# Five new engine orders for a four-layer graph network, and a score pass that holds its own wait

## The chip, the cores and the metric

The kernel runs on the 8 cores of one Trainium2 chip. Each core computes two of the 16 graphs on its own; nothing passes between cores. The time is device microseconds of the slowest core. A core has TensorE (matrix products and transposes; PE in the profile), VectorE (DVE), ScalarE (ACT), GpSimd (POOL) and SyncE (SP), which here issues the DMAs. Each engine runs its own instruction stream in order, and they meet at semaphores.

## The reference, cut to what matters

x is 16 x 512 x 256 (float32), adj is 16 x 512 x 512 (0 or 1). Four layers follow each other, each on h = relu(layernorm(x)), with its result added to x:

```python
h = jnp.maximum(_layernorm(x), 0.0); x = x + gat0(h, adj)      # one head over 512 keys, leaky relu, masked softmax, elu
h = jnp.maximum(_layernorm(x), 0.0); x = x + mha1(h, adj)      # 8 heads of 32: q k^T, masked softmax, times v, relu, Wo
h = jnp.maximum(_layernorm(x), 0.0); x = x + gat2(h, adj)      # 8 heads: e = leaky(s_i + s_j), masked softmax, elu
h = jnp.maximum(_layernorm(x), 0.0); x = x + mha3(h, adj)      # as 1, then gate = sigmoid([c, x] Wg + bg)
# with, in layers 1 and 3:
scores = jnp.where(mask, jnp.einsum('bhnd,bhmd->bhnm', q, k) / sqrt_dk, -jnp.inf)
out = jnp.einsum('bhnm,bhmd->bhnd', softmax(scores), v)
```

## The kernel before

A core works on 2 graphs and 4 layers, 8 "visits" v: layer v // 2 of graph v % 2. The two graphs are half a phase apart, so that one graph's attention lies beside the other's other layers. All work is cut into steps, and a step is written kind:numbers, the first number being v. `TABLES` (line 44) holds, for each of the five engines, the order of its steps. An engine walks its table and emits for each step its own part; a step that it has no part in emits nothing there. What a step waits for is found from the steps' places in the tables (`COUNT`, `done`), so a new table changes the order of the instructions and the values that the waits compare with, and nothing else. The rings follow the tables too: three PSUM banks for products of scores (`SCORE_BANKS`), two for transposes (`TRANS_BANKS`), two for everything else (`MISC`), and 7 SBUF buffers for probabilities (`RING`).

The kinds that are spoken of below:

- stats:v, norm:v: mean and variance of x on VectorE, the power -0.5 on GpSimd, and the normalized tiles (line 887) on VectorE. ht:v.j: the transposes of h on TensorE, moved out with a relu by ScalarE.
- mask:g.j, maskt:g.j: the mask of graph g from the adjacency (VectorE); its transposes (TensorE), moved by VectorE.
- e:v.t (layer 0): a masked row of scores on VectorE, the exponential on ScalarE. The leaky relu is on the engine that `LEAKS` names: d VectorE (two more instructions, lines 918 and 924), a ScalarE. s2:v gives the row that all e of a visit need, v0:v.t the values.
- qk:v.b.w (layers 1 and 3): four heads of q (w = 0) or k (w = 1). ScalarE writes the high part of the product, VectorE the rest (line 892), and twelve DMAs of SyncE stack both for exact products. vp:v.j: two tiles of values.
- sc:v.n: one head's scores of 128 rows: the product (TensorE, line 1222), the score pass (VectorE, line 933: mask, scale and row maximum in one instruction) and the exponential (ScalarE, line 777). Visits 2, 3, 6 and 7 have 32 each.
- tr:v.n: the four transposes of one sc's or e's probabilities (line 1229). `MOVERS` names the engine that moves them out of PSUM: a ScalarE (line 786), d VectorE (line 464).
- pv:v.q: a quarter of probabilities times values (line 1256); ri, rb, no: the reciprocal sums, their spread over GpSimd, TensorE and ScalarE, and the normalized output on VectorE; nh is no for one half of the last four heads of visit 7. y:v.j: the output product of layer 1.
- rows, cols, rs, rt, xp, xa, xb, ms, bc, pc, z2 (layer 2): the factors of the scores, split into three bf16 parts (xp, xa, xb), masked sums (ms), the edges of one head (bc: four VectorE instructions, line 1014) and their products (pc: 48 matmuls, then ScalarE and four GpSimd instructions). z2:v needs every pc of its visit.
- elu, elu2: the end of layers 0 and 2 on VectorE (lines 1035 and 1041) with an exponential on ScalarE.
- ga, gate, cn, ch, xh (layer 3): the gate's products (ga: its part that doesn't need the last heads), the transposes of the attention's result, and xh:v.j, in which GpSimd adds the relu of the normalized tiles to x (lines 652 and 654). bias:0: GpSimd's split of the gate's bias.

The score pass waits for two things: the transposes that last read its buffer (`probs_free`, line 432) and its product. In the kernel before both stand on one semaphore increment of VectorE (line 932), and the pass behind it carries no wait. Of the waits that stand directly before an instruction the first one is carried by the instruction itself, and the others by an instruction of the sequencer ahead of it. A transpose's move on VectorE has one wait, its own.

Of the kernel before, what the change touches and what calls it, by code (L numbers as in the profile page):

```python
# [1371 lines left out]
```

How the kernel before makes its waits and increments, by code:

```python
        def split_free(eng, step):  # L425
            last = previous(*step[1:3])
            if last is not None:
                for head in range(4):
                    eng.wait_ge(stacked[last[1]][head], stacks(last[0]))
# [1 line left out]
        def probs_free(eng, step):  # L432
            last = back(step, SCORES, RING)
            if last is not None:
                eng.wait_ge(S["probst_made"], done("probst_made", ("tr",) + last[1:]))
# [1 line left out]
        def edges_free(eng, step):  # L438
            last = back(step, BCS, EDGE_BUFS)
            if last is not None:
                eng.wait_ge(S["pc_made"], done("pc_made", ("pc",) + last[1:]))
# [1 line left out]
        def move_probs_t(eng, by, step, copy):  # L444
            _, v, n = step
            bank = ptrans[turn(step, TRANS_BANKS) % 2]
            eng.wait_ge(S["probst_made"], done("probst_made", step))
            if layer(v) == 0:
                k = turn(step, TR0)
                if k >= 2:
                    eng.wait_ge(S["out0_made"], done("out0_made", ("pv0",) + TR0[k - 2][1:]))
                return copy(probs0_t[:, k % 2, :, :], bank[:, :].rearrange("p (c q) -> p c q", c=NT))
            _, t, head = unpack(n)
            quarter = quarter_of(step)
            if step == tiles_moved(by, quarter)[0]:
                if quarter >= 2:
                    eng.wait_ge(S["out_made"], done("out_made", QUARTERS[quarter - 2]))
                else:
                    eng.wait_ge(S["mask_ready"], done("mask_ready", *tiles("mask", quarter)))
```

## Time and profile before

| what | value |
|---|---|
| time, median of 3 runs | 312.63 us (312.52 to 312.87) |
| the profiled execution | 312.48 us |
| its span on the slowest core | 310.6 us (308.0 to 310.6 over the cores) |
| TensorE busy | 292.5 us, 94% |
| VectorE busy | 254.4 us, 82% |
| ScalarE busy | 217.8 us, 70% |
| GpSimd busy | 81.4 us, 26% |

A busy share is the time in which the engine had an instruction, over the span. Matmuls overlap, so that TensorE's share isn't its share of peak. The chain that ended last is TensorE to 61% and VectorE to 12%.

### The profile page before, as it was taken

How to read it: one execution, taken by the hardware profiler on the slowest of the kernel's cores; microseconds unless marked ns; L12 is line 12 of the kernel's file. 1: busy time of each engine (PE TensorE's matmuls, PEld its weight loads, DVE VectorE, ACT ScalarE, POOL GpSimd, SP SyncE). 2: the span in 40 equal slices, each digit the busy share in tenths (PEclk: the TensorE clock that was granted, in tenths of full speed). 3: DMA queues.
4: the chain of work that ended last, by engine and by line, in shares of the span. 5: the costliest groups of instructions: out<-in, count | busy, mean ns of one | idle time of the engine just before them, and what ended most of it. 6: DMA issues, size and time to landing. Idle time of an engine off the chain costs nothing.

```text
span 310.6 us, 7469 instructions; the slowest of 8 cores (308.0 to 310.6 us)
## 1 busy us (share of the span) xinstructions
PE 292.5 (94%) x2652; PEld 223.4 (72%) x2652; DVE 254.4 (82%) x630; ACT 217.8 (70%) x515; POOL 81.4 (26%) x138
## 2 busy tenths in 40 slices
...
GB/s 162 308 272 39 1 2 186 36 185 1 144 64 1 80 194 0 2 2 5 1 2 35 170 0 3 0 132 75 5 0 3 47 155 2 140 65 1 2 68 70
DMA packets 14938, 20.68 MB, mean 67 GB/s; under 512 B 2355, under 2 KB 7734, under 8 KB 14902
## 3 DMA queue, kind: packets, MB, share of 16 engines
...
q8 instruction: 22, 0.36, 0.5%
q14 instruction: 14, 0.11, 0.2%
...
## 4 chain that ended last, share of the span: by engine, by line
PE 61%; DVE 12%; issue 4%; ACT 3%; DMA 2%; SPq 1%; POOL 1%; DVEq 0%; POOLq 0%; ACTq 0%
PE ptrans L1229 15%; PE pscore L1222 9%; PE pmisc L1192 7%; PE ptrans L1333 7%; PE pout L1256 7%; DVE probs L933 4%; PE pmisc L1316 3%; PE pmisc L1184 2%; PE pscore L1307 2%; PE pmisc L1307 2%; PE pmisc L1147 2%; DMA stack<-split 2%; DVE vx L994 2%; ACT probs L777 1%; PE pmisc L1270 1%
## 5 line engine op out<-in xcount | busy, mean ns | idle before, releaser
L933 DVE CUSTOM_DVE_ANT_0 probs<-pscore,mask 128x512 f32<-128x512 f32 x128 | 84.8, 685 | 22.8 <-issue 15.9
L777 ACT ACTIVATE probs<-probs,shift 128x512 f32<-128x512 f32 x128 | 91.2, 715 | 13.7 <-DVE shift L933 13.4
L1229 PE MATMUL ptrans<-ident,probs 128*128 128x128 f32 x544 | 78.8, 274 | 4.0 <-ACT probs_t L786 2.5
L1229 PEld LDWEIGHTS ptrans<-ident,probs 128*128 128x128 f32 x544 | 63.7, 140 | 20.5 <-issue 7.8
L786 ACT ACTIVATE probs_t<-ptrans 128x512 f32<-128x512 f32 x91 | 52.4, 591 | 13.6 <-PE ptrans L1229 12.5
L1222 PE MATMUL pscore<-stack 96*128 96x512 f32 x128 | 56.9, 485 | 4.8 <-DVE shift L933 3.4
L1014 DVE SCALAR_TENSOR_TENSOR edges<-pscore,steep_sj,edge_t 128x512 bf16<-128x512 f32 x60 | 40.1, 741 | 0.7 <-PE pscore L1323 0.5
L1222 PEld LDWEIGHTS pscore<-stack 96*128 96x128 f32 x128 | 22.9, 190 | 14.2 <-issue 6.3
L647 POOL COPY rb<-rinv 128x512 f32<-128x512 f32 x8 | 5.2, 652 | 100.1 <-DVE rinv L947 100.1
L579 POOL TENSOR_TENSOR rstd<-vare,power 128x4 f32<-128x4 f32 x8 | 8.6, 1079 | 78.5 <-DVE vare L882 78.5
L1256 PE MATMUL pout<-probs_t,val 128*32 128x256 f32 x480 | 28.8, 382 | 0.2 <-issue 0.2
L464 DVE COPY probs_t<-ptrans 128x512 f32<-128x512 f32 x37 | 25.1, 686 | 3.5 <-PE ptrans L1229 3.3
L1333 PEld LDWEIGHTS ptrans<-part,edges 128*128 128x128 bf16 x768 | 24.4, 97 | 1.9 <-DVE edges L1014 0.7
L1333 PE MATMUL ptrans<-part,edges 128*128 128x66 bf16 x768 | 25.5, 193 | 0.0
L777 ACT ACTIVATION_READ_ACCUMULATOR probs<-probs,shift 128x1 f32 x128 | 24.5, 192 | 0.0
L1256 PEld LDWEIGHTS pout<-probs_t,val 128*32 128x32 f32 x480 | 14.4, 109 | 10.7 <-issue 2.7
L698 ACT ACTIVATE ht<-pmisc 128x512 f32<-128x512 f32 x16 | 9.2, 594 | 14.3 <-PE pmisc L1147 14.3
L713 ACT ACTIVATE split<-pmisc 128x512 fp32r<-128x512 f32 x16 | 9.4, 593 | 10.8 <-PE pmisc L1192 8.9
L874 DVE BATCH_NORM_STATS2 bn<-x 128x6 f32<-128x256 f32 x32 | 11.3, 412 | 6.1 <-DMA x<-in_x 6.1
L1184 PE MATMUL pmisc<-w_v,ht 128*128 128x256 f32 x64 | 15.1, 381 | 0.6 <-DVE edge_t L864 0.6
L1237 PE MATMUL pmisc<-val,vx 128*128 128x256 f32 x64 | 15.1, 381 | 0.0
L1192 PE MATMUL pmisc<-ht,w_qk 128*128 128x512 f32 x32 | 15.0, 595 | 0.0
(156 smaller groups left out, 470.5 us busy)
## 6 DMA issues: line engine op xcount, KB each, us to landing
...
```

What stands on the lines that cost most here:

```text
L464: return copy(dst, bank[:, :].rearrange("p (c q) -> p c q", c=NT))
L777: sc.activation(buf[:, :], buf[:, :], ACT.Exp, scale=-1.0, bias=shift[g][:, step[2]:step[2] + 1], accum_out=sums[g][:, b, t, head:head + 1 ...
L786: move_probs_t(act, "act", step, lambda o, i: sc.activation(o, i, ACT.Copy))\
L933: vec.tensor_tensor_reduce(out=probs[turn(step, SCORES) % RING][:, :], in0=pscore[turn(step, SCORE_BANKS) % 3][:, :], in1=mask[g][:, t, :] ...
L1014: ins = vec.scalar_tensor_tensor(out=dst[:, t, :], in0=row[:, :], scalar=steep_sj[g][:, t, h:h + 1], in1=edge_t[g][:, t, :], op0=ALU.is_lt ...
L1184: last = mm(bank[:, D * k:D * k + D], hts[:, c, P * t:P * t + P], wv[:, c, :], start=c == 0, stop=c == DC - 1)
L1192: last = mm(bank[:, :], wp[:, c, P * b:P * b + P], hts[:, c, :], start=c == 0, stop=c == DC - 1)
L1222: mm(score_bank(step)[:, :], stack[b][:, 0, head, P * t:P * t + P], stack[b][:, 1, head, :], start=True, stop=True).then_inc(S["scores_mad ...
L1229: last = nc.tensor.transpose(dst[:, P * c:P * c + P], src[:, P * c:P * c + P], ident[:, :])
L1237: last = mm(bank[:, 0:D], src[:, c, :], val[g][:, c, 0:D], start=c == 0, stop=c == NT - 1)
L1256: last = mm(bank[32 * head:32 * head + 32, 2 * P * half:2 * P * (half + 1)], val[g][:, c, col:col + DK], src[:, head, c, :], start=c == 0, ...
L1333: last = mm(dst[:, 2 * XW * t:2 * XW * (t + 1)], src[:, c, P * t:P * t + P], part3[k][:, c, h, :], start=n == 0, stop=n == 3 * NT - 1)
```

## The change

All five tables, `MOVERS` and `LEAKS` are replaced, and the score pass waits in another form. SyncE's table is the same, and so is the set of steps of each engine that do anything. Of the 128 probability tiles of layers 1 and 3 VectorE moves 34 where it moved 37, and ScalarE 94 where it moved 91. Of the orders the diff is cut to the places that matter below.

```diff
 "pe"
-w0:0 ht:0.0 ht:0.1 v0:0.2 v0:0.3 v0:0.1 v0:0.0 s2:0 ht:1.0 ht:1.1 v0:1.3 v0:1.2 v0:1.0 tr:0.1 v0:1.1 tr:0.0 s2:1
+w0:0 ht:0.0 ht:0.1 v0:0.3 v0:0.0 v0:0.1 s2:0 v0:0.2 ht:1.0 ht:1.1 v0:1.3 v0:1.2 tr:0.1 v0:1.0 v0:1.1 tr:0.0 pv0:0.1
...
-qk:2.0.0 qk:2.0.1 pv0:1.3 vp:2.0 vp:2.1 sc:2.1 sc:2.9 sc:2.0 sc:2.8 sc:2.2 tr:2.1 sc:2.3 qk:2.1.0 sc:2.4 tr:2.9
+qk:2.0.0 qk:2.0.1 pv0:1.3 vp:2.1 vp:2.0 maskt:0.0 sc:2.1 sc:2.9 sc:2.8 qk:2.1.0 sc:2.2 tr:2.1 sc:2.3 sc:2.11 sc:2.4
...
-sc:3.15 tr:3.2 ht:4.0 ht:4.1 sc:3.9 tr:3.7 rows:4 vp:4.0 sc:3.11 tr:3.6 cols:4 vp:4.1 sc:3.17 maskt:0.1 tr:3.15
-sc:3.18 tr:3.13 vp:3.1 tr:3.10 vp:3.0 sc:3.16 sc:3.12 sc:3.20 tr:3.9 sc:3.22 tr:3.14 pv:3.0 tr:3.11 sc:3.21 bc:4.0
+ht:4.0 sc:3.15 sc:3.6 ht:4.1 sc:3.10 rows:4 vp:4.1 sc:3.11 tr:3.6 cols:4 vp:4.0 sc:3.14 sc:3.17 tr:3.13 tr:3.9
+maskt:0.1 sc:3.20 tr:3.15 vp:3.1 sc:3.21 tr:3.14 sc:3.18 vp:3.0 maskt:1.0 sc:3.12 tr:3.10 tr:3.11 sc:3.16 sc:3.22
...
-tr:6.3 tr:6.5 sc:6.10 tr:6.8 tr:6.9 sc:6.13 pv:6.0 bc:5.1 bc:5.2 bc:5.3 pc:5.0 ms:5.3 ms:5.0 sc:6.16 ms:5.1 ms:5.2
+sc:6.12 qk:6.1.1 tr:6.9 sc:6.14 sc:6.15 pv:6.0 bc:5.1 bc:5.3 bc:5.2 pc:5.0 ms:5.2 ms:5.3 ms:5.0 pc:5.1 bc:5.4 ms:5.1
+sc:6.18 sc:6.16 tr:6.8 pc:5.3 bc:5.5 tr:6.14 sc:6.25 bc:5.6 tr:6.12 pc:5.2 tr:6.10 sc:6.19 pc:5.4 pc:5.5 bc:5.7
...
-pc:5.5 sc:6.24 tr:6.14 sc:6.25 pc:5.7 sc:6.17 sc:6.20 sc:6.21 tr:6.18 tr:6.16 sc:6.19 tr:6.17 rb:6.0 tr:6.20 pv:6.1
-sc:6.23 tr:6.22 tr:6.24 sc:6.28 sc:6.29 tr:6.25 tr:6.21 sc:6.27 tr:6.19 tr:6.23 sc:6.26 ht:7.0 ht:7.1 sc:6.31
+tr:6.15 pc:5.6 tr:6.13 sc:6.17 sc:6.21 tr:6.18 sc:6.24 pc:5.7 sc:6.20 sc:6.22 tr:6.16 tr:6.25 sc:6.23 sc:6.31 pv:6.1
+tr:6.22 tr:6.19 tr:6.24 sc:6.26 rb:6.0 tr:6.17 sc:6.29 tr:6.21 tr:6.23 sc:6.27 tr:6.20 sc:6.30 ht:7.0 ht:7.1 tr:6.26
...
-rb:7.0 tr:7.29 sc:7.31 tr:7.25 sc:7.26 sc:7.28 tr:7.30 tr:7.27 pv:7.2 tr:7.24 tr:7.28 ga:7.0 tr:7.26 tr:7.31 cn:7.0
-rb:7.1 pv:7.3 ch:7.0 gate:7.0 ga:7.1 ch:7.1 gate:7.1
+tr:7.18 sc:7.28 cn:7.0 sc:7.31 tr:7.27 tr:7.29 pv:7.2 tr:7.30 tr:7.25 ga:7.0 tr:7.26 rb:7.1 tr:7.24 ga:7.1 tr:7.28
+tr:7.31 gate:7.0 ch:7.0 pv:7.3 ch:7.1 gate:7.1
 "dve"
-tr:2.5 stats:0 norm:0 tr:2.13 w0:0 tr:0.0 stats:1 tr:7.29 tr:7.17 norm:1 tr:6.17 mask:0.0 tr:3.18 e:0.1 e:0.0
+tr:7.16 stats:0 norm:0 tr:7.29 w0:0 stats:1 mask:0.0 norm:1 e:0.1 e:0.0 pv0:0.1 mask:0.1 mask:1.0 e:0.2 pv0:0.0
...
-sc:3.14 rows:4 sc:3.11 rs:4 tr:2.19 tr:3.6 rt:4 sc:3.17 xp:4 maskt:0.1 sc:3.18 tr:3.15 tr:3.0 tr:3.10 xa:4.3 xa:4.0
+rt:4 sc:3.14 tr:2.5 tr:3.13 sc:3.17 sc:3.20 maskt:0.1 xp:4 sc:3.21 sc:3.18 xa:4.2 xa:4.0 xa:4.1 tr:3.1 tr:3.14
+xa:4.3 maskt:1.0 tr:3.31 tr:3.27 sc:3.12 sc:3.16 tr:3.22 sc:3.22 ri:3.0 bc:4.0 tr:7.12 tr:2.30 sc:3.19 bc:4.1 bc:4.2
...
-ri:6.0 sc:6.24 sc:6.25 sc:6.17 tr:3.2 sc:6.20 sc:6.21 sc:6.19 z2:5 elu:5.0 elu:5.1 elu2:5.0 elu2:5.1 stats:7 tr:3.1
-sc:6.23 sc:6.28 norm:7 sc:6.29 sc:6.26 sc:6.31 tr:6.23 sc:6.27 tr:2.18 qk:7.0.0 no:6.0 sc:6.30 qk:7.0.1 sc:7.1
+sc:6.25 bc:5.6 sc:6.19 bc:5.7 tr:3.2 sc:6.17 tr:6.10 sc:6.21 sc:6.24 tr:1.1 sc:6.20 sc:6.22 sc:6.23 ri:6.0 z2:5
+elu:5.0 tr:3.9 elu:5.1 elu2:5.0 elu2:5.1 stats:7 sc:6.31 tr:3.8 sc:6.26 norm:7 sc:6.29 sc:6.27 sc:6.28 no:6.0
 "pool"
-stats:0 stats:1 stats:2 bias:0 stats:3 rb:2.0 rb:2.1 stats:4 rs:4 rt:4 xp:4 xb:4.3 xb:4.0 xb:4.2 xb:4.1 rb:3.0
-pc:4.0 pc:4.1 pc:4.3 pc:4.2 pc:4.4 pc:4.5 pc:4.6 pc:4.7 stats:6 rb:3.1 stats:5 rs:5 rt:5 xp:5 xb:5.0 xb:5.1 xb:5.2
-xb:5.3 xh:6.1 pc:5.0 pc:5.1 pc:5.2 pc:5.3 pc:5.4 pc:5.6 pc:5.5 pc:5.7 rb:6.0 xh:6.0 stats:7 rb:6.1 xh:7.1 rb:7.0
-rb:7.1 xh:7.0
+stats:0 stats:1 stats:2 stats:3 bias:0 rb:2.0 rb:2.1 stats:4 rs:4 rt:4 xp:4 xb:4.2 xb:4.0 xb:4.1 xb:4.3 rb:3.0
+pc:4.0 pc:4.1 pc:4.3 pc:4.2 pc:4.4 pc:4.5 pc:4.6 pc:4.7 stats:6 xh:6.1 rb:3.1 xh:6.0 stats:5 rs:5 rt:5 xp:5 xb:5.0
+xb:5.1 xb:5.2 xb:5.3 pc:5.0 pc:5.1 pc:5.3 pc:5.2 pc:5.4 pc:5.5 pc:5.6 pc:5.7 rb:6.0 stats:7 xh:7.0 rb:6.1 rb:7.0
+xh:7.1 rb:7.1
 MOVERS
-    0: "addd",
+    0: "dadd",
     1: "aaad",
-    2: "aadddaadaadadaddadaadaadaaddddaa",
-    3: "aaaaaaddaadaaaaadaaaaaaaadaadada",
-    6: "aaaaaaaaaaaaaaaaaaaaaaadaadaaaaa",
-    7: "dadaadaaaaddadadaaddaadaaaaddaad",
+    2: "daaddaadaaaadaddadaadadaadadddaa",
+    3: "aaaadaaaaaaaaddaaaaaaaaaadaadada",
+    6: "adaaaaaaaaaaaaaaaaaaaaaaaaaaadaa",
+    7: "ddaaaddaaaadadadaaddaaaaaaaddaad",
-LEAKS = {0: "daaa", 1: "adaa"}
+LEAKS = {0: "daaa", 1: "aaaa"}
 the score pass, VectorE
-                    probs_free(dve, step)
                     t = unpack(step[2])[1]
                     dve.wait_ge(S["scores_made"], done("scores_made", step))
-                    dve.sem_inc(carried, 1)
+                    probs_free(dve, step)
                     vec.tensor_tensor_reduce(out=probs[turn(step, SCORES) % RING][:, :],
```

After it the product's wait is the first one ahead of the pass, so the pass carries it, and the wait for the buffer stands on a sequencer instruction ahead.

## Rows read from the trace of the kernel before

**Rows 1.** The page: an engine's busy us, share of the span, instructions.
```profile
PE 292.5 (94%) x2652; PEld 223.4 (72%) x2652; DVE 254.4 (82%) x630; ACT 217.8 (70%) x515; POOL 81.4 (26%) x138
```

**Rows 2.** Stretches: start:end, length; busy us (instructions) of PE, PEld, DVE, ACT, POOL; clock, DMA.
```profile
105.00:161.00 56.00, 53.18 (x718) 42.30 (x716) 53.53 (x112) 44.26 (x108) 26.08 (x47) 1.00 0.17 40
179.00:228.00 49.00, 46.16 (x603) 35.91 (x603) 46.00 (x92) 35.35 (x89) 27.28 (x48) 1.00 0.16 34
228.00:238.00 10.00, 7.68 (x73) 5.69 (x74) 9.70 (x26) 7.99 (x19) 4.25 (x4) 1.00 0.00 0
238.00:306.00 68.00, 67.93 (x515) 51.81 (x513) 46.30 (x114) 48.16 (x115) 8.09 (x7) 0.97 0.26 59
```

**Rows 3.** Waits, whole span: who, line, for what; us in total, times, longest.
```profile
DVE probs L933 <- issue: 15.9, 16, 3.7
DVE probs L933 <- PE pscore L1222: 2.9, 5, 1.2
```

**Rows 4.** Timeline, TensorE and VectorE, 96 to 107: start, us, instruction [idle before <-releaser].
```profile
96.71 0.58 PE L1222 MATMUL pscore<-stack 96*128 96x512 f32 x1
97.47 0.69 DVE L933 CUSTOM_DVE_ANT_0 probs<-pscore,mask 128x512 f32<-128x512 f32 x1 [1.47 <-issue]
106.10 0.60 PE L1229 MATMUL ptrans<-ident,probs 128*128 128x128 f32 x4
106.73 0.69 DVE L464 COPY probs_t<-ptrans 128x512 f32<-128x512 f32 x1 [0.49 <-PE ptrans L1229]
```

**Rows 5.** Timeline, 15 to 41: norm:1, e:1.1's leaky step, norm:2, ht:2.0.
```profile
15.53 1.38 DVE L887 TENSOR_SCALAR hn<-x,mv,rstd 128x256 f32<-128x256 f32 x4 [1.24 <-POOL rstd L579]
...
30.47 0.48 DVE L918 TENSOR_SCALAR probs<-probs,val 128x512 f32<-128x512 f32 x1
...
31.05 0.69 DVE L924 SCALAR_TENSOR_TENSOR probs<-probs 128x512 f32<-128x512 f32 x1
...
38.27 1.82 DVE L887 TENSOR_SCALAR hn<-x,mv,rstd 128x256 f32<-128x256 f32 x4 [0.51 <-POOL rstd L579]
40.15 0.33 PE L1147 MATMUL pmisc<-ident,hn 128*128 128x128 f32 x1 [0.36 <-DVE hn L887]
```

**Rows 6.** Timeline of TensorE at 52 us; then the chain that ended last (start, us, what).
```profile
51.88 0.51 PE L1222 MATMUL pscore<-stack 96*128 96x512 f32 x1 [0.75 <-DVE shift L933]
...
53.73 1.72 PE pmisc L1192 x4
61.37 0.45 PE pmisc L1215 x8
79.01 0.44 PE ptrans L1229 x4
88.57 0.70 PE pscore L1222 x3
```

**Rows 7.** Timelines at 114 and 156 us; between them xa, grouped by line.
```profile
114.29 2.75 DVE L994 TENSOR_TENSOR vx<-val,fa 128x256 f32<-128x256 f32 x4
L999 DVE TENSOR_TENSOR vx<-vx,part 128x528 f32<-128x528 f32 x8 | 7.4, 948 | 0.0
155.89 1.11 PE L1229 MATMUL ptrans<-ident,probs 128*128 128x128 f32 x8 [1.30 <-ACT probs_t L786]
```

**Rows 8.** Timelines of VectorE, GpSimd and TensorE, 229 to 237: elu, xh:6.0, sc:6.27.
```profile
230.17 2.28 DVE L1035 SCALAR_TENSOR_TENSOR x<-hn,x 128x512 f32<-128x512 f32 x2
232.38 1.28 DVE L1041 SCALAR_TENSOR_TENSOR x<-ez,x 128x512 f32<-128x512 f32 x2
229.99 1.31 POOL L654 TENSOR_TENSOR x<-ez,x 128x512 f32<-128x512 f32 x1
236.47 0.50 PE L1222 MATMUL pscore<-stack 96*128 96x512 f32 x1 [1.97 <-DVE shift L933]
```

**Rows 9.** Timeline of VectorE at 302 us: nh:7.1.
```profile
301.62 0.42 DVE L967 TENSOR_TENSOR ot<-pscore,rb 128x256 f32<-128x256 f32 x1
```

**Rows 10.** Cores: us from the first to the last instruction, mean granted TensorE clock.
```profile
core 1: 308.0 us, clock 1.000
```

More of the change, by code:

```diff
@@ new lines @@
+bc:4.6 bc:4.5 tr:3.12 pc:4.2 pc:4.4 bc:4.7 rb:3.0 tr:3.21 pc:4.5 pc:4.6 tr:3.18 sc:3.27 sc:3.23 tr:3.16 sc:3.29
+pc:4.7 sc:3.31 sc:3.24 sc:3.25 tr:3.22 tr:3.19 sc:3.26 pv:3.1 tr:3.23 tr:3.27 tr:3.31 sc:3.28 tr:3.24 sc:3.30
+tr:3.29 tr:3.26 pv:3.2 tr:3.25 tr:3.30 ht:6.0 ht:6.1 tr:3.28 qk:6.0.0 qk:6.0.1 rb:3.1 pv:3.3 y:3.0 sc:6.1 sc:6.0
+y:3.1 vp:6.0 tr:6.0 sc:6.2 sc:6.4 maskt:1.1 sc:6.11 tr:6.1 sc:6.6 tr:6.4 ht:5.0 sc:6.3 ht:5.1 rows:5 vp:5.0 sc:6.9
+sc:6.5 cols:5 sc:6.7 vp:5.1 tr:6.3 sc:6.8 tr:6.6 bc:5.0 vp:6.1 tr:6.11 tr:6.2 qk:6.1.0 sc:6.10 tr:6.7 tr:6.5 sc:6.13
@@ L104 @@
+sc:7.18 sc:7.25 tr:7.23 sc:7.29 tr:7.22 sc:7.26 gate:6.1 bc:4.4 tr:7.29 sc:7.30 sc:7.24 sc:7.28 sc:7.31 tr:7.30
+tr:7.25 rb:7.1 tr:7.24 tr:7.26 gate:7.0 bc:5.7 gate:7.1
 """,
     "dve": """
-tr:2.5 stats:0 norm:0 tr:2.13 w0:0 tr:0.0 stats:1 tr:7.29 tr:7.17 norm:1 tr:6.17 mask:0.0 tr:3.18 e:0.1 e:0.0
-mask:0.1 e:0.2 pv0:0.1 tr:0.1 mask:1.0 mask:1.1 e:0.3 tr:7.30 e:1.0 tr:0.2 tr:6.5 pv0:0.0 e:1.2 pv0:0.3 pv0:0.2
-tr:0.3 e:1.1 tr:7.8 elu:0.0 pv0:1.0 elu2:0.0 elu:0.1 elu2:0.1 stats:2 pv0:1.1 pv0:1.2 e:1.3 norm:2 elu:1.0 ad:0
@@ L109 @@
-pv0:1.3 tr:1.3 qk:2.0.0 tr:3.31 tr:6.18 qk:2.0.1 elu2:1.0 elu:1.1 elu2:1.1 stats:3 tr:6.24 sc:2.1 sc:2.9 sc:2.0
-sc:2.2 tr:1.2 sc:2.3 tr:1.0 sc:2.8 tr:3.4 norm:3 sc:2.4 sc:2.11 tr:2.2 sc:2.7 qk:2.1.0 sc:2.14 qk:2.1.1 tr:2.3
-sc:2.6 tr:6.16 tr:3.19 sc:2.5 maskt:0.0 sc:2.13 tr:2.7 tr:2.4 sc:2.15 sc:2.12 sc:2.17 sc:2.10 wa:0 tr:3.8 tr:7.16
-tr:2.14 sc:2.18 sc:2.16 sc:2.20 sc:2.21 tr:7.25 tr:2.15 sc:2.25 tr:7.23 tr:2.12 tr:2.10 sc:2.22 tr:7.12 sc:2.19
-tr:2.17 ri:2.0 tr:6.4 qk:3.0.0 tr:6.31 sc:2.27 qk:3.0.1 tr:2.20 tr:6.11 tr:7.24 sc:2.23 sc:2.26 no:2.0 sc:2.24
```

124 lines of the change are left out of this document (61 added, 63 removed).

## The prediction

> **What bounds the kernel now.** I read the page's busy shares first, then the stretches between stage boundaries, then the waits, and last the timelines around each gap. TensorE is busy 94% of the span, VectorE 82% [rows 1]. The stretches tell more. In 105 to 161 us (layer 2 of graph 0) VectorE works 53.5 of 56 us, in 179 to 228 (layer 2 of graph 1) 46.0 of 49: both engines are full and VectorE has 3 us left. In 228 to 238 TensorE works 7.7 of 10 us while VectorE works 9.7: that is one serial chain. In 238 to 306 TensorE is never idle, and its granted clock is 0.97 [rows 2]. So from 39 to 105 and after 238 only less idle time of TensorE pays; in the two layer-2 stretches only less VectorE time ahead of z2 pays; at the boundaries the length of the chain pays. The amount of arithmetic stays (three transposes' moves pass from VectorE to ScalarE), so I add up what each boundary gains or loses.
>
> The profiled execution took 312.48 us for a span of 310.6; the median of the three runs is 312.63, so 0.15 us is added at the end.
>
> **1. The wait of the score pass.** VectorE's score pass idled 16 times for "issue" (15.9 us) and 5 times for the product (2.9 us) [rows 3]. "Issue" here is a wait carried by the semaphore increment ahead of it, which the profile can't name. In one such case the product ended at 96.71 + 0.58 = 97.29 and the pass began at 97.47, 0.18 us later; a transpose's move, whose wait is its own, began 0.03 us after its transposes (106.10 + 0.60 = 106.70, then 106.73) [rows 4]. So the new form saves about 0.14 us each time that the product is last: 21 x 0.14 = 2.9 us of VectorE's time. Most of the 21 lie where TensorE is the bound, and there VectorE's lateness is hidden by the next transposes. Six or so lie in the full stretches or in front of a stage's end. I take 0.9 us; the ends are 0 and 2.9. The wait for the buffer (the transposes of seven passes before) stands alone ahead of it, and keeps its 0.18 us. Queued behind it is the same work as before.
>
> By the Trainium skill ("VectorE: DVE Perf Modes", The DRAIN you can't avoid) eight copies take as long with a semaphore after each as with one: "the semaphore costs nothing extra here". Read as a rule for waits this would make the edit worth 0 and the forecast 0.9 us higher; the two pairs of rows say that where the wait stands does cost time.
>
> **2. Start to the first transposes of layer 1 (38.8 us).** Four things change. mask:0.0 goes ahead of norm:1, into the 1.24 us in which VectorE idles for GpSimd's power [rows 5], if its adjacency has landed; that hides some 0.6 us. e:1.1's leaky step passes to ScalarE, which removes the instructions of 0.48 and 0.69 us from VectorE, 1.0 us with their overlap. s2:0 comes one value tile earlier on TensorE, so the score rows are there sooner. GpSimd's bias work leaves norm:2's side: norm:2 took 1.82 us beside the bias instructions, against 1.38 for the norm of graph 1, and TensorE idled 0.36 us for its last tile at 40.15, with smaller waits ahead of it [rows 5]. Between 23 and 38 TensorE ran without idle time, so it can only gain its own head start (about 0.8) and the stall at norm:2 (about 1.0). I take 1.7 us; ends 0.4 and 2.4, since ScalarE takes 0.7 us more work for e:1.1.
>
> **3. First products of layer 1 (52 us).** Before, three products fill the three banks while VectorE is in stats:3, and TensorE idles 0.75 us, then 0.20. The new order puts maskt:0.0 (0.45 us) ahead of the products and qk:2.1.0 (1.72 us) ahead of the fourth [rows 6]. That covers the wait. But VectorE's own queue is as long as before and meets the rest of the queue sooner. I take 0.7; ends 0 and 1.2.
>
> **4. Layer 2 of graph 0 (105 to 161 us).** maskt:0.1 now precedes xp:4 (2.75 us [rows 7]), so vp:3.0 no longer waits behind it. Against that maskt:1.0 (0.6 us) comes into the full stretch, and the new move tr:3.14 stands on VectorE behind maskt:0.1, xp:4, two score passes and three xa (0.95 us each [rows 7]): from sc:3.20 on 0.6 + 2.75 + 1.2 + 2.85 + 0.6 = 8.0 us. TensorE has, ahead of tr:3.11, which needs that bank, two vp (1.72 each, as qk), three groups of transposes (0.44), three products (0.70 together) and a maskt (0.45) [rows 6]: 5.9 us. Cost: from 0 to 2.0, and I take 0.4, since VectorE's total is nearly the same. At z2:4 TensorE stalled 1.30 us for ScalarE's moves [rows 7]; one score pass less lies between z2:4 and norm:6, and maskt:1.0 is gone from there: gain 0.4; ends -1.0 and 1.9. The two cancel.
>
> **5. Layer 2 of graph 1 (179 to 228 us).** sc:6.16 waited for the stack's DMA. The new order puts sc:6.18 and sc:6.16 behind two more ms and one pc, which covers it. But VectorE is the bound, and it gets three steps more before z2:5: maskt:1.1, the move of tr:6.1, and sc:6.23, some 0.6 us each (1.28 us for two such passes [rows 8]), 1.8 us in all. It had 3.0 us idle, of which denser spacing of the xa steps and the gone DMA wait can return half. Cost 0.7; ends 0 and 1.9.
>
> **6. The chain z2:5 to ht:7.0 (228 to 238 us).** GpSimd's xh:6.0 ran beside this chain. Beside its second half (x<-ez,x at 229.99, 1.31 us) VectorE's two relu-and-add steps took 2.28 us, where the two adds after them took 1.28 [rows 8]. The new order runs both xh:6 at graph 0's stage end (about 162 to 169 us), next to steps that read PSUM. So 1.0 us leaves the chain, and z2:5 may start 0.3 us sooner after pc:5.7. All of this is on the path: TensorE idled 1.97 us for the score bank at 236.47 [rows 8], and after 238 it is never idle. I take 1.2; ends 0.3 and 1.4.
>
> The Trainium skill ("SBUF — State Buffer", Who interferes with whom) says that a VectorE instruction with two SBUF inputs contends with a GpSimd instruction that reads SBUF, and one with at most one SBUF input outside the two-port modes does not. By this the new place of xh beside qk:6.0.0 and the score passes is free; by the row of norm:2 beside the bias, VectorE could lose up to 0.44 us there, in idle time of its own.
>
> **7. The end.** ga:7.1 now runs before pv:7.3, so nothing covers nh:7.1. Its 0.42 us [rows 9] and two hand-overs stand bare between pv:7.3 and ch:7.1, where before TensorE was busy to the end. Cost 0.6; ends 0.3 and 1.0.
>
> **Sum.** -0.9 - 1.7 - 0.7 - 0 + 0.7 - 1.2 + 0.6 = -3.2 us. 312.48 - 3.2 = 309.3; with 0.15 for the median, 309.4 us.
>
> **Rivals.**
> - *VectorE swallows the early gains.* With VectorE full from 105 to 228, only what shortens its queue counts, and items 2 and 3 come back as idle time of VectorE at layer 2. For: rows 2. Against: the stage boundaries are chains that start earlier when the stage before ends earlier. Then 1.2 + 0.9 - 0.6 - 0.7 = 0.8 and a third of items 2 and 3 remain: 312.6 - 1.6 = 311.0.
> - *The clock holds.* Core 6 fell below the full 2.4 GHz once TensorE had idled near 236, core 1 did not: 308.0 us at clock 1.000 [rows 10] against core 6's 310.6. A clock of 0.97 over 68 us [rows 2] would be 2.0 us if all of it scaled; I take 1.2, since a part fell into waits. If the shorter chain spares all cores the fall: 309.4 - 1.2 = 308.2. Against: the idle time is now one piece, at sc:6.27, which waits for sc:6.31 behind stats:7; by my count it is 2.7 us, longer than the 1.97 before.
> - *Slower: VectorE's queue in layer 2 is the wrong way round.* Place: tr:3.11 behind tr:3.14's move, and z2:5 behind three more passes. Price: 2.0 + 1.9 in place of 0.4 + 0.7, 2.8 us more, and a second fall of the clock at 118 us, 1.2 us more: 309.4 + 4.0 = 313.4. It decides from 3.2 us of such loss on. For: the counts in items 4 and 5. Against: three moves less on VectorE, 1.8 us over the run, and shorter waits.
> - *No net effect*: the orders trade stall for stall, 312.3.
>
> **Numbers.** Chances: forecast 0.50, swallowed 0.17, clock holds 0.15, slower 0.10, no net effect 0.08. About 0.2% (0.6 us) is what a measurement of this kernel tells from no change. Faster than 312.0: the forecast, the clock case and most of the swallowed one, 0.79; within: 0.10; slower: 0.11. The range that leaves out 2 in 10 is 306.9 to 312.4; its low end takes the clock case with items 1 and 3 at their better ends.
>
> **What would show it.** Of item 1: no "issue" wait ahead of the score pass, late products met after 0.04 us. Of 2: ht:2.0 at 37 us, norm:2 1.38 us long. Of 3: no idle time of TensorE near 50. Of 4: idle time ahead of tr:3.11. Of 5: VectorE from norm:5 to z2:5 in 50 us (49.3 before). Of 6: the two relu steps 1.3 us long, ht:7.0 under 9 us after z2:5. Of 7: 0.6 us idle ahead of ch:7.1. The forecast is wrong if layer 1 gives back the start's gain, or if a single wait of over 2 us stands on TensorE in 110 to 130.

## The result, and the profile after

| | before | after |
|---|---|---|
| time, median of 6 runs | 312.87 us (312.52 to 313.37) | 307.11 us (306.75 to 307.42) |
| the profiled execution | 312.48 us | 306.9 us |
| its span: slowest core; all cores | 310.6; 308.0 to 310.6 us | 305.0; 304.0 to 305.0 us |
| VectorE busy | 254.4 us | 246.0 us |

The ratio is 0.982, with a 95% interval of 0.980 to 0.984: 5.8 us less. The forecast was 309.4 us, 3.2 us less. The sign is right and the time is inside the range, but 2.6 us of the gain was not in the sum. One of the six runs of after took 339.65 us with the cores of one die at a lower clock throughout; it counts in the median here (307.05 us without it), and such runs are left out of the range and of every figure below.

The page of the kernel after, busy time by engine (answers [rows 1]) and two of its groups (idle time before them, behind the last bar). The change moved every line below 931 up by one, so L932 is the score pass and L1221 its product.

```profile
PE 289.8 (95%) x2652; PEld 220.8 (72%) x2652; DVE 246.0 (81%) x625; ACT 219.2 (72%) x519; POOL 79.2 (26%) x138
...
L932 DVE CUSTOM_DVE_ANT_0 probs<-pscore,mask 128x512 f32<-128x512 f32 x128 | 83.3, 684 | 11.1 <-PE pscore L1221 8.9
L1228 PE MATMUL ptrans<-ident,probs 128*128 128x128 f32 x544 | 79.0, 275 | 4.7 <-ACT probs_t L786 4.1
```

Stretches of the kernel after with the same lengths as in [rows 2], the last one two us shorter, at the same stages:

```profile
102.00:158.00 56.00, 53.83 (x725) 43.40 (x723) 51.92 (x114) 44.27 (x107) 24.98 (x47) 1.00 0.17 40
175.00:224.00 49.00, 47.54 (x619) 36.86 (x622) 47.22 (x97) 36.43 (x90) 23.68 (x44) 1.00 0.16 34
224.00:234.00 10.00, 7.55 (x70) 5.09 (x62) 9.24 (x27) 9.27 (x22) 2.43 (x4) 1.00 0.00 0
234.00:300.00 66.00, 65.36 (x511) 49.54 (x511) 43.12 (x109) 47.55 (x114) 7.70 (x7) 1.00 0.25 57
```

The reader is to see the third number from the right in the last row, the granted clock: 1.00, where the row of before that answers to it has 0.97. VectorE still fills the two layer-2 stretches. The two profiles are of different cores, core 6 before and core 1 after, and that matters. Cores of after, span and mean granted clock:

```profile
core 0: 304.0 us, clock 1.000
core 1: 305.0 us, clock 1.000
core 2: 304.3 us, clock 0.990
core 3: 304.2 us, clock 0.997
core 4: 304.8 us, clock 0.990
```

and of before (core 1 stands in [rows 10]):

```profile
core 0: 309.2 us, clock 0.992
core 4: 309.7 us, clock 0.993
core 6: 310.6 us, clock 0.993
core 7: 308.1 us, clock 0.998
```

In before, the two cores whose clock held took 308.0 and 308.1 us and the others 309.2 to 310.6. In after, cores 2 and 4 lost as much clock and yet took no longer than the rest. So the gain is 3.0 and 3.6 us on cores 1 and 7, near the 3.2 of the sum, and 4.6 to 6.6 us on the other six. The time is that of the slowest core.

Where the clock fell: stretches of 4 us of before, core 6, ahead of and behind the wait at 236 us of [rows 8]; then of after, core 2 (columns as in [rows 2]).

```profile
234.00:238.00 4.00, 2.03 (x15) 1.56 (x14) 3.80 (x16) 2.39 (x5) 1.04 (x1) 1.00 0.00 0
238.00:242.00 4.00, 4.00 (x13) 2.92 (x12) 3.02 (x10) 1.68 (x3) 0.00 (x0) 0.57 0.02 6
242.00:246.00 4.00, 4.00 (x18) 2.57 (x17) 2.46 (x7) 3.26 (x8) 0.00 (x0) 1.00 0.00 0
```

```profile
226.00:230.00 4.00, 2.38 (x18) 1.81 (x17) 3.87 (x9) 3.90 (x10) 0.00 (x0) 0.98 0.00 0
230.00:234.00 4.00, 4.00 (x21) 3.55 (x20) 3.92 (x16) 2.61 (x7) 1.67 (x2) 0.59 0.01 2
234.00:238.00 4.00, 4.00 (x16) 2.10 (x14) 2.96 (x8) 3.24 (x7) 2.12 (x2) 1.00 0.00 0
```

Core 6 of before had TensorE at work for 2.03 of 4 us, and then ran near the lower level of 1.2 GHz just where the serial chain was over and TensorE's queue was full (4.00 of 4, with 13 instructions). On core 2 of after the fall comes 8 us earlier, 4 of them because the whole stage is that much ahead, and so it lies where VectorE (3.92 of 4) still works on the chain. There it cost little: from norm:5 (174 us) to the end cores 2 and 4 took 130.1 us and the other six 129.7 to 129.9. In before the four cores that fell here took 130.8 to 131.7 us for the same way, and the other four 129.4 to 130.8. In before, cores 2, 4, 5 and 6 fell between 236 and 242 us, and cores 0 and 3 between 155 and 164 us, behind the 1.30 us of [rows 7]; 1 and 7 fell nowhere before their last product. So every fall in before stood behind one of the two stage ends.

### The profile page after: what moved, and what is told of

Its sections match the earlier page's. It is cut to its first block, busy times and chain, and to the rows that moved or that the text cites. A ratio compares the mean times of both kernels' runs of the same rounds, so it can differ in the third digit from the quotient of the medians.

```text
span 305.0 us, 7467 instructions; the slowest of 8 cores (304.0 to 305.0 us)
## 1 busy us (share of the span) xinstructions
PE 289.8 (95%) x2652; PEld 220.8 (72%) x2652; DVE 246.0 (81%) x625; ACT 219.2 (72%) x519; POOL 79.2 (26%) x138
## 4 chain that ended last, share of the span: by engine, by line
PE 69%; DVE 14%; POOL 6%; issue 5%; ACT 4%; DMA 1%; SPq 0%; POOLq 0%; DVEq 0%; ACTq 0%
PE ptrans L1228 15%; PE pout L1255 8%; PE pmisc L1191 7%; PE pscore L1221 7%; PE pmisc L1236 5%; PE pmisc L1315 3%; PE pmisc L1146 3%; DVE edges L1013 3%; PE pmisc L1183 3%; PE ptrans L1332 3%; PE pmisc L1159 2%; PE pmisc L1269 2%; DVE probs L932 2%; PE pscore L1306 2%; PE pmisc L1306 2%
## 5 line engine op out<-in xcount | busy, mean ns | idle before, releaser
L932 DVE CUSTOM_DVE_ANT_0 probs<-pscore,mask 128x512 f32<-128x512 f32 x128 | 83.3, 684 | 11.1 <-PE pscore L1221 8.9
L786 ACT ACTIVATE probs_t<-ptrans 128x512 f32<-128x512 f32 x94 | 54.3, 594 | 11.9 <-PE ptrans L1228 11.0
L1221 PE MATMUL pscore<-stack 96*128 96x512 f32 x128 | 53.9, 472 | 1.3 <-DVE shift L932 1.2
L464 DVE COPY probs_t<-ptrans 128x512 f32<-128x512 f32 x34 | 23.0, 686 | 10.4 <-PE ptrans L1228 10.1
L1221 PEld LDWEIGHTS pscore<-stack 96*128 96x128 f32 x128 | 22.0, 190 | 6.2 <-issue 2.8
L777 ACT ACTIVATION_READ_ACCUMULATOR probs<-probs,shift 128x1 f32 x128 | 25.2, 197 | 0.0
```

Source lines behind the costliest of these rows:

```text
L464: return copy(dst, bank[:, :].rearrange("p (c q) -> p c q", c=NT))
L777: sc.activation(buf[:, :], buf[:, :], ACT.Exp, scale=-1.0, bias=shift[g][:, step[2]:step[2] + 1], accum_out=sums[g][:, b, t, head:head + 1 ...
L786: move_probs_t(act, "act", step, lambda o, i: sc.activation(o, i, ACT.Copy))\
L932: vec.tensor_tensor_reduce(out=probs[turn(step, SCORES) % RING][:, :], in0=pscore[turn(step, SCORE_BANKS) % 3][:, :], in1=mask[g][:, t, :] ...
L1221: mm(score_bank(step)[:, :], stack[b][:, 0, head, P * t:P * t + P], stack[b][:, 1, head, :], start=True, stop=True).then_inc(S["scores_mad ...
```

## The experiments

Each run of each kernel gives span and mean granted clock of all eight cores. In the table a core is "at full clock" with a mean of 0.997 or more. It has "one fall" from 0.990 to 0.994 (core 6 of before, with its one fall, has 0.993), and more below. Between the two the mean doesn't decide, for the clock also falls behind TensorE's last product, where TensorE has no work left. Core 5 of after has 0.996 and no other fall than this one:

```profile
300.00:304.00 4.00, 0.00 (x0) 0.00 (x0) 1.79 (x5) 0.66 (x2) 0.00 (x0) 0.74 0.38 131
```

Two cores of before_maskt, though, have 0.995 with a fall at 156 us. The last column counts 0.994 and less. The cores between, and those below 0.990 (61 of 80 in front_before), are in neither column of spans; "one fall" has only two cores in before_fill and one in after_oldwait. Times and slowest cores are medians over the runs, the two columns of spans are medians over the cores, and the last is a mean. Ratios are to the runs of before made beside the kernel. These differed by up to 0.3 us in the column at full clock (308.1 beside before_wait, start_before, front_before and after_oldwait, 308.4 beside the others), so steps of 0.3 us between distant rows say nothing.

| kernel | time us | ratio (95%) | slowest core | at full clock | one fall | cores with falls, of 8 |
|---|---|---|---|---|---|---|
| before (68 runs) | 312.6 to 313.1 | 1 | 310.7 to 311.1 | 308.1 to 308.4 | 309.5 to 309.7 | 4.4 to 4.8 |
| before_wait | 312.07 | 0.998 (0.996 to 1.000) | 310.2 | 307.2 | 308.8 | 5.6 |
| before_xh | 310.99 | 0.994 (0.992 to 0.996) | 309.1 | 307.3 | 308.8 | 2.1 |
| before_maskt | 312.58 | 1.000 (0.997 to 1.002) | 310.7 | 307.6 | 308.9 | 6.5 |
| before_both | 311.31 | 0.995 (0.993 to 0.998) | 309.4 | 306.8 | 308.5 | 3.8 |
| before_fill | 311.94 | 0.996 (0.993 to 0.999) | 310.0 | 309.2 | 311.4 | 0.2 |
| mid_before | 310.68 | 0.993 (0.990 to 0.996) | 308.8 | 307.2 | 308.1 | 2.5 |
| start_before | 308.01 | 0.985 (0.983 to 0.988) | 306.1 | 305.8 | 305.8 | 2.3 |
| after_bias | 307.83 | 0.983 (0.978 to 0.987) | 306.0 | 305.5 | 305.6 | 1.7 |
| after_oldwait | 307.68 | 0.984 (0.981 to 0.986) | 305.7 | 304.9 | 304.7 | 0.2 |
| after_moves | 307.20 | 0.980 (0.976 to 0.984) | 305.3 | 304.5 | 304.9 | 0.8 |
| after_tail | 308.89 | 0.988 (0.984 to 0.991) | 307.0 | 306.3 | 306.7 | 2.8 |
| front_before | 314.09 | 1.005 (1.003 to 1.007) | 312.2 | none | 310.6 | 8.0 |
| after | 307.05 | 0.982 (0.980 to 0.984) | 305.2 | 304.4 | 304.8 | 1.4 |

In 67 of the 68 runs of before the slowest core was one with a mean of 0.995 or less, and in 1 of 5 runs of after.

**The wait alone, on the old orders and off the new ones**

```diff
 before_wait: the kernel before with
-                    probs_free(dve, step)
                     t = unpack(step[2])[1]
                     dve.wait_ge(S["scores_made"], done("scores_made", step))
-                    dve.sem_inc(carried, 1)
+                    probs_free(dve, step)
 after_oldwait: the kernel after with the reverse
```

> The old orders with the new form of the wait alone. My prediction gave this 0.9 us: 312.0 us where the kernel before takes 312.9. Rival 1: the late products lie where VectorE's lateness is hidden, no change, 312.9. Rival 2: the shorter wait is worth most of the 2.9 us that 21 late products add up to, and explains why the whole change gained 2.5 us more than I summed: 310.5 or less. In the profile: no issue waits ahead of the score pass, late products met after 0.04 us.

> The new orders with the old form of the wait. If the wait is worth 0.9 us on any order: 308.0 us where the changed kernel takes 307.1. If the new orders have put the late products where they cost nothing: 307.2. If the orders were chosen for the short wait and lean on it: 309 or more.

On the old orders the edit takes 0.9 us off a core at full clock (308.1 to 307.2), but only 0.6 us off the time, with an interval that reaches no change, while more cores fell (5.6 against 4.6 beside it). VectorE's waits, after_oldwait (first two) and after (last one):

```profile
DVE probs L933 <- issue: 7.9, 7, 5.1
DVE probs L933 <- PE pscore L1222: 3.4, 4, 1.4
```

```profile
DVE probs L932 <- PE pscore L1221: 8.9, 9, 5.0
```

The wait of the chip is named now and no "issue" is left. The new orders have 11 late products in place of the 21 of [rows 3], so there the edit has half as many places to pay at: 0.6 us between two medians (307.68 and 307.05) whose intervals overlap, and 0.5 us at full clock (304.9 and 304.4).

**The orders in parts.** start_before has layer 0 in the old orders and with the old leaky step, front_before everything up to rows:4 (105 us), mid_before everything up to qk:6.0.0 (163 us). All three have the new wait.

```diff
 start_before, front_before, mid_before: the kernel after with
-orders, MOVERS and LEAKS of after
+of each order the part up to ht:2.0 / rows:4 / qk:6.0.0 from before, the rest from after
```

> The new kernel with only layer 0 (all up to ht:2.0 and norm:2, with GpSimd's bias work beside norm:2 and the leaky step of e:1.1 on VectorE) in the old orders. The trace of the change shows 0.35 us gained at ht:2.0 (median of the cores) and 0.9 at norm:2: 307.5 to 308.0 us. Rival, item 2 of my prediction as it was sized (1.7 us): 308.8. No loss at all (TensorE's stream is full in 39 to 105 anyway): 307.1.

> The new kernel, but layers 0 and 1 of graph 0 and what lies beside them (all up to rows:4, about 105 us) in the old orders, movers and leaks. In the trace the changed kernel is 2.7 us ahead at stats:4. If the later stages start earlier by as much as this one ends earlier: 307.1 + 2.7 = 309.8 us. Rival (VectorE, full in layer 2, swallows the early gains): about 308.0. If my items 2 and 3 were right in size and the rest of the gain lies later: 309.5, but with only 1 us of it after 39 us.

> The kernel after, with all orders, movers and leaky steps of before up to the first qk step of graph 0's second part (qk:6.0.0, 163 us), and the new orders from there on. It separates the back half. By the forecast's items 5, 6 and 7 and a third of item 1 the back half is worth 0.7 - 1.2 + 0.6 - 0.3 = -0.2 us at full clock: cores without a fall 308.0 less, with the rest of item 1 in the front, 0.6, so 307.4. Clock theory: no costly fall near 236, falls near 157 on some cores: slowest core 308.7, time 310.8. Rival, the back half's orders hold half of the whole gain of 5.5 us at any clock: cores without a fall at 306.3, time 309.9.

At full clock mid_before (307.2) is the same as before_wait (307.2): the orders behind 163 us, items 5 to 7, are worth nothing there, or 0.3 us by the difference of the runs beside them. Yet the slowest core gains 1.4 us, from 310.2 to 308.8, and 2.5 cores fall in place of 5.6. start_before against after (305.8 and 304.4) makes layer 0 worth 1.4 us. What lies between, 307.2 to 305.8, is 1.4 us for layer 1 and for layer 2 of graph 0.

front_before says nothing about its parts, for the seam made a stall of its own. TensorE's timeline at the seam, core 6, and the stretches from there:

```profile
123.99 1.09 PE L1227 MATMUL ptrans<-ident,probs 128*128 128x128 f32 x4 [4.06 <-DVE probs_t L463]
```

```profile
120.00:124.00 4.00, 0.01 (x1) 0.04 (x1) 3.91 (x9) 1.96 (x4) 1.24 (x1) 0.79 0.00 0
124.00:128.00 4.00, 4.00 (x27) 2.21 (x31) 3.54 (x9) 3.75 (x9) 4.00 (x4) 0.50 0.00 0
128.00:132.00 4.00, 4.00 (x37) 2.53 (x30) 2.16 (x4) 1.36 (x3) 0.76 (x2) 0.86 0.02 4
```

A wait of 4.06 us, and then some 4 us at half clock, on all eight cores. It is the same picture as at 236 us, larger.

**The two stage ends.** xh is GpSimd's work that item 6 moved; maskt:1.0 stood between z2:4 and norm:6 in before.

```diff
 before_xh: the kernel before with, on GpSimd
-stats:6 rb:3.1 stats:5 ... xb:5.3 xh:6.1 pc:5.0 ... rb:6.0 xh:6.0 stats:7
+stats:6 xh:6.1 rb:3.1 xh:6.0 stats:5 ... xb:5.3 pc:5.0 ... rb:6.0 stats:7
 before_maskt: the kernel before with maskt:1.0 on TensorE behind pv:2.3, on VectorE behind no:2.1
-... tr:3.27 maskt:1.0 tr:3.26 ...   |  ... sc:3.28 maskt:1.0 norm:6 ...
+... pv:2.3 maskt:1.0 sc:3.8 ...     |  ... no:2.1 maskt:1.0 sc:3.8 ...
 before_both: both
```

> The kernel before, with only GpSimd's two head blocks xh:6.1 and xh:6.0 moved to the stage end of graph 0 (around rb:3.1). Item 6 of the prediction (two-input VectorE steps slow down beside GpSimd): the relu steps after z2:5 last 0.69 us each in place of 1.68 and 0.68, ht:7.0 follows z2:5 in under 9 us, and every core gains 1.0 us: 311.6 against 312.6. Clock theory (in before, TensorE's clock falls to half at one of two stage ends, near 157 and near 238 us, on six of eight cores, and that costs 1.3 to 2.5 us on these cores): the shorter wait at 236 takes the fall at 238 away from most cores, but the fall at 157 stays on some, so the slowest core gains 1.0 to 1.5 us: 311.3. Rival, that the chain is hidden: 312.5.

> The kernel before, with only the mask step maskt:1.0 moved from the stretch z2:4 to norm:6 to the end of layer 1 of graph 0, where VectorE has idle time. Theory that item 4 was mis-sized because a step between z2:4 and norm:6 stands on the path with its whole 0.6 us: norm:6 comes 8.5 us after z2:4 in place of 9.1, and 312.0 results. Forecast's own view of it (part of the 0.4 us of gain there): 312.3. Clock theory: also no core falls at 157 any more, and the slowest core is then one with the fall at 238, so the same 312.0; cores that fall at neither take 0.6 us less than 308.0. Rival, TensorE's wait for ScalarE's moves (1.30 us) sets the stage end and not VectorE: 312.6.

> The kernel before with both moves, the two xh:6 and maskt:1.0. If the two gains add and no more: 311.0. Clock theory: with both stage ends shorter, no or few cores fall to half clock, and the slowest core comes down to the level of the unfallen ones (308.0 less 1.6 = 306.4 us of span, so 308.5 to 309.5 of time) and the spread between the cores goes from 2.6 to about 1 us. If instead the falls stay with shorter waits: 311.0, spread as before.

VectorE's relu steps of before_xh, core 5 (2.28 us before [rows 8]):

```profile
228.16 1.29 DVE L1035 SCALAR_TENSOR_TENSOR x<-hn,x 128x512 f32<-128x512 f32 x2
```

before_xh takes 1.1 us off at full clock (308.4 to 307.3), as item 6 had it. The time falls by 1.9 us (0.6%, 0.4 to 0.8), and only 2.1 of 8 cores still fall, against 4.4: in its profiled run none near 236 and three at 155 to 161.

before_maskt is the miss that taught most. At full clock it gains 0.8 us, and so it does with one fall, but the time doesn't move. Its VectorE and TensorE at the stage end, core 7:

```profile
160.50 0.73 DVE L887 TENSOR_SCALAR hn<-x,mv,rstd 128x256 f32<-128x256 f32 x2 [0.54 <-POOL rstd L579]
```

```profile
156.10 1.11 PE L1229 MATMUL ptrans<-ident,probs 128*128 128x128 f32 x8 [1.73 <-ACT probs_t L786]
157.77 1.94 PE L1229 MATMUL ptrans<-ident,probs 128*128 128x128 f32 x8 [0.56 <-ACT probs_t L786]
```

On VectorE the step had covered GpSimd's power; on TensorE it had covered 0.45 us of the wait for ScalarE, which grew from 1.30 [rows 7] to 1.73 us. With the longer wait came more falls: 6.5 cores in 8 against 4.4, and in the profiled run six cores fell at this stage end. The transposes that ran into the fall took 1.94 us in place of 1.11. before_both has nearly the sum of both gains at full clock (306.8, 1.6 us less) and again more falls than before_xh (3.8 against 2.1), and its time is no better.

**More work for TensorE**

```diff
 before_fill: the kernel before with, on TensorE
-                    for k in range(2):
+                    for k in [0, 1] * (3 if step == ("maskt", 1, 0) else 1):
...
-                    mm(...)
+                    for _ in range(5 if step == ("sc", 6, 29) else 1): last = mm(...)
-... sc:6.28 sc:6.29 tr:6.25 tr:6.21 sc:6.27 ...
+... sc:6.28 tr:6.25 tr:6.21 sc:6.29 sc:6.27 ...
```

> The kernel before with more work for TensorE: the products of maskt:1.0 are made three times over and the one of sc:6.29 five times (same values into the same bank, ahead of the same signal), and sc:6.29 stands behind tr:6.21. That fills 0.9 of the 1.30 us in which TensorE waits at 155 us and 1.3 of the 1.97 us at 236 us; no order of another engine changes. Clock theory (the waits at the stage ends bring the falls to half clock, a fall costs the core 1.4 us, and the slowest of eight cores nearly always has one or two): cores without a fall stay at 308.2 us of span, the falls become rare (2 of 8 cores or fewer, against 5 of 8), the slowest core comes to 309.3 or less and the time to 311.3. Rival, the falls don't hang on these waits, or cost the slowest core nothing: 312.7, or above it by the added work.

TensorE of before_fill, core 2, at both stage ends; then its stretch behind the second:

```profile
153.01 1.50 PE L1215 MATMUL pmisc<-ident_b,mask 128*128 128x128 bf16 x24
155.38 1.11 PE L1231 MATMUL ptrans<-ident,probs 128*128 128x128 f32 x8 [0.42 <-ACT probs_t L786]
...
234.14 1.39 PE L1223 MATMUL pscore<-stack 96*128 96x512 f32 x5
236.42 0.50 PE L1223 MATMUL pscore<-stack 96*128 96x512 f32 x1 [0.89 <-DVE shift L933]
```

```profile
238.00:242.00 4.00, 4.00 (x16) 2.22 (x15) 3.41 (x10) 2.14 (x5) 0.00 (x0) 1.00 0.02 6
```

The waits are 0.42 and 0.89 us in place of 1.30 and 1.97, and falls are rare: 0.2 cores in 8 against 4.8. The added work isn't free, since a core at full clock takes 0.8 us more (309.2; the expectation had 0). All the same the slowest core takes 1.1 us less and the kernel is faster than before, by 0.4% (0.1 to 0.7). More products, no order of another engine changed, and a shorter time: this shows that the falls were part of the time, and that the two waits brought them. The expected 311.3 us is missed by 0.6, most of those 0.8.

**Item 2: the bias beside norm:2**

```diff
 after_bias: the kernel after with, on GpSimd
-stats:2 stats:3 bias:0
+stats:2 bias:0 stats:3
```

> The kernel after, with only GpSimd's bias step back between stats:2 and stats:3, as in before. Theory from the two traces (VectorE's norm:2 takes 1.83 and ad:0 2.92 us beside the bias, 1.38 and 1.51 us without it, and TensorE's ht:2.0 is held for norm:2 from 38.4 on): both rows go back to the longer values, qk:2.0.0 starts 1.0 us later, and the time is 0.9 us longer, 308.0. Rival, VectorE's slack behind norm:2 takes it up and only norm:2's own 0.44 us stays: 307.5.

VectorE's copies in ad:0 (scaled diagonals, 12 of 32x2 elements), grouped between 36 and 54 us, in after and then in after_bias:

```profile
L847 DVE COPY adiag<-a_cols 32x2 f32<-32x2 f32 x12 | 1.2, 154 | 0.0
```

```profile
L847 DVE COPY adiag<-a_cols 32x2 f32<-32x2 f32 x12 | 2.3, 243 | 0.0
L887 DVE TENSOR_SCALAR hn<-x,mv,rstd 128x256 f32<-128x256 f32 x4 | 1.8, 518 | 0.5 <-POOL rstd L579 0.5
```

Both slow forms come back with the bias, and so does a third: the relu step between them took 1.08 us (0.69 in after). Together they cost 1.1 us at full clock and 0.8 us of time, near the 0.9 of the theory. The copies were not all slowed: the median stayed at 154 ns, and the longest took 595. The Trainium skill ("SBUF — State Buffer", Who interferes with whom) lists copies and tensor-scalar steps among VectorE's instructions that can take the port pair shared with GpSimd. The rows agree: 243 against 154 ns in the mean, 518 against 411 ns. The rule for one SBUF input in the same section of the Trainium skill, by which the prediction called xh's new place free, holds too: VectorE's qk:6.0.0 step, at 162.94 us beside xh:6.0 (from 162.52), took 0.69 us as everywhere.

**Item 4: VectorE's moves**

```diff
 after_moves: the kernel after with tr:3.10 (behind xa:4.3) and tr:3.16 (behind sc:3.23) on VectorE
-    3: "aaaadaaaaaaaaddaaaaaaaaaadaadada",
+    3: "aaaadaaaaadaaddadaaaaaaaadaadada",
```

> The kernel after, with the moves of tr:3.10 and tr:3.16 back on VectorE (behind xa:4.3 and sc:3.23, as in before) in place of ScalarE. Theory for item 4's missing 1.4 us: between stats:4 and z2:4 VectorE, the full engine, has 2 moves of 0.6 us fewer in after than in before. Then z2:4 comes 1.2 us later and so does the end: 308.3. Rival, the two moves lay in idle time and ScalarE was the one that needed relief: 307.1 or less.

No effect (304.5 and 304.4 at full clock). VectorE's two moves fewer are not what item 4 lacked; the rival holds.

**Item 7: TensorE's last steps**

```diff
 after_tail: the kernel after with, on TensorE
-ga:7.0 tr:7.26 rb:7.1 tr:7.24 ga:7.1 tr:7.28 tr:7.31 gate:7.0 ch:7.0 pv:7.3 ch:7.1 gate:7.1
+ga:7.0 tr:7.26 rb:7.1 tr:7.24 tr:7.28 tr:7.31 ga:7.1 pv:7.3 ch:7.0 gate:7.0 ch:7.1 gate:7.1
```

> The kernel after, with only TensorE's last steps in another order: ga:7.1 (2.9 us of products) directly behind tr:7.31, then pv:7.3, ch:7.0, gate:7.0, ch:7.1, gate:7.1. Item 7 of the prediction: the 0.64 us in which TensorE waits for nh:7.1 ahead of ch:7.1 are covered by ch:7.0 and gate:7.0, and the transposes' moves are covered by ga:7.1, so the end comes 0.6 us sooner: 306.5 against 307.1. Rival, that the end is a chain through VectorE and ScalarE behind gate:7.0 (gate:7.0's sigmoid now comes 1.5 us later): 307.1 or a little more.

TensorE of after at the bare hand-over, core 1, and then of after_tail, core 2:

```profile
299.27 0.41 PE L1282 MATMUL pmisc<-ident,ot 128*128 128x128 f32 x2 [0.64 <-DVE ot L966]
```

```profile
292.87 1.06 PE L1227 MATMUL ptrans<-ident,probs 128*128 128x128 f32 x8 [1.32 <-ACT probs_t L785]
```

A miss, 1.8 us slower than after. The 0.64 us are covered, but ga:7.1 had stood between tr:7.24 and tr:7.28, and there it hid ScalarE's rb:7.1 and moves. The wait came back twice as long, and TensorE's last product ends 0.7 us later (301.26 for 300.54). The two profiled cores lie 1.3 us apart, and the other 0.6 stand behind that product. gate:7.0 now comes later, and its two steps on VectorE, at 300.66 and 301.39 us (0.69 us each), are still ahead of gate:7.1's, where in after they began at 299.04 and 299.75.

## Why the prediction was right in sign and short in size

The account at full clock, from the column of the table:

| part | forecast | measured | from |
|---|---|---|---|
| 1, the wait | -0.9 | -0.9 | before, before_wait |
| 2, start | -1.7 | -1.4 | start_before, after |
| 3 and 4, layer 1 and layer 2 of graph 0 | -0.7 | -1.4 | mid_before, start_before |
| 5 to 7, behind 163 us | +0.1 | 0.0 | before_wait, mid_before |
| sum | -3.2 | -3.7 | |
| slowest core over a core at full clock | not in the sum | 2.6 before, 0.8 after: -1.8 | |
| all | -3.2 | -5.5 (the times: -5.8) | |

**The step that failed** is the clock. The sum was made against core 6's span, and took for granted that its distance from core 1, 2.6 us [rows 10], would stay. The rival "the clock holds" was the right mechanism, with three things wrong. The clock did not hold on every core: 1.4 of 8 still fell, cores 2 and 4 in the profile, but a fall there cost some 0.4 us. Its price of 1.2 us was argued ("since a part fell into waits") and not read: the difference between the cores was there to read, and the measured part is 1.8 us. Its chance of 0.15 came from counting one idle piece of 2.7 us at sc:6.27. The longest wait there, on TensorE of after, core 1, is half of that, because the products and moves ahead of it spread it over four places:

```profile
226.64 1.11 PE L1228 MATMUL ptrans<-ident,probs 128*128 128x128 f32 x8 [0.38 <-ACT probs_t L786]
229.72 0.63 PE L1228 MATMUL ptrans<-ident,probs 128*128 128x128 f32 x4 [1.29 <-ACT probs_t L786]
230.91 1.11 PE L1228 MATMUL ptrans<-ident,probs 128*128 128x128 f32 x8 [0.32 <-ACT probs_t L786]
232.48 0.50 PE L1221 MATMUL pscore<-stack 96*128 96x512 f32 x1 [0.46 <-DVE shift L932]
```

And the rival looked at one stage end of two: cores 0 and 3 had their fall at 157 us.

That the 1.8 us belong to the falls is borne out twice. In before_fill and in after_oldwait only 0.2 cores of 8 fall, and there too the slowest core lies 0.8 us over a core at full clock. So 0.8 us is the distance without falls.

**Item 1** was right on the old orders, 0.9 us at full clock; on the new ones it is 0.5. VectorE's pass now begins 0.04 us after a late product, as the forecast said; after, core 1 (181.16 + 0.81 = 181.97):

```profile
181.16 0.81 PE L1221 MATMUL pscore<-stack 96*128 96x512 f32 x2
182.01 0.69 DVE L932 CUSTOM_DVE_ANT_0 probs<-pscore,mask 128x512 f32<-128x512 f32 x1 [0.72 <-PE pscore L1221]
```

The sentence of the Trainium skill ("VectorE: DVE Perf Modes", The DRAIN you can't avoid), read as a rule for waits, would have made the edit worth 0. before_wait goes against that reading.

**Item 2** came to 1.4 of 1.7 us. Its mark was wrong: ht:2.0 starts at 38.3 us (median of the cores) and not at 37. The gain is inside and behind it, because in before ht:2.0 was held for norm:2's tiles. By qk:2.0.0 TensorE is 1.3 us ahead, counted by its start less the usual durations of all it had done by then. The term that the sum didn't have is ad:0, 2.92 us beside the bias and 1.51 without.

**Item 3** was right: TensorE's timeline from 49 to 55 us shows no idle time, and by ht:3.0 start_before is 1.0 us ahead of before_wait by the same count, of which 0.2 are lost again by rows:4. The forecast was 0.7.

**Item 4** was too low, at 0 for about -0.6 (the 1.4 of the table less item 3's 0.8). The wait ahead of tr:3.11 came as forecast:

```profile
119.75 0.63 PE L1228 MATMUL ptrans<-ident,probs 128*128 128x128 f32 x4 [0.57 <-DVE probs_t L464]
```

But the charge of 0.4 us for it found no counterpart in the time: z2:4 keeps its distance from stats:4 (51.9 us in both, medians; 51.7 in before_wait, so at most 0.2 beside the same form of wait). The forecast's other half, 0.4 us for the stage end, measured 0.9 (norm:6 comes 8.1 us after z2:4, 9.1 before), in line with before_maskt's 0.8 at full clock.

**Items 5 and 6** were right in size: norm:5 to z2:5 takes 49.7 us for 49.0 (medians; forecast 0.7 more), and z2:5 to ht:7.0 takes 8.6 for 9.9, 1.3 us less (forecast 1.2; 0.9 of it in before_xh, with the move of xh alone). Of item 5's cost the last 0.47 us are not VectorE's queue, as the forecast had it, for z2:5 stood idle for GpSimd's part of a pc. That step, then the relu steps after z2:5 and the adds, core 1 of after:

```profile
224.99 0.56 DVE L1020 TENSOR_SCALAR ez<-vx 128x32 f32<-128x32 f32 x1 [0.47 <-POOL vx L681]
...
227.23 1.29 DVE L1034 SCALAR_TENSOR_TENSOR x<-hn,x 128x512 f32<-128x512 f32 x2
228.44 1.29 DVE L1040 SCALAR_TENSOR_TENSOR x<-ez,x 128x512 f32<-128x512 f32 x2
```

**Item 7** was right in place, with its 0.64 us ahead of ch:7.1 (forecast 0.6).

Of the rivals, "VectorE swallows the early gains" fell: layer 0's 1.4 us reach the end whole. "Slower" and "no net effect" fell with the sign.

What stays open: how layer 1 and item 4 share their 1.4 us with certainty, since front_before couldn't tell, and what decides whether a given core falls at a given stage end, for the same kernel's cores differ from run to run.
